# A mixture of experts' low up products in opposite row halves, with mask rows placed by DMA

## What was changed

The low part of an up product now uses 64 rows: rows 0 to 63 for even experts, 64 to 127 for odd ones. `K2` holds four copies of the activations' low operand in each half (two VectorE copies of 64x4x512), and row 0 of each half, for each of the four experts, is the expert's mask, written there by a DMA from a new tile `MS`. The bias b1 moves from the product into the gelu. All four low products of a half of the experts follow their four high ones. `turn_masks` moves ahead of the second four low products, and ScalarE's copy of the masks ahead of the last four gelus. VectorE's copies stand behind the masks; the moments are split in two. `down_bias` reads `MS`.

```diff
+            def place_masks(i, par):
+
+                sp.wait_ge(f1.xh_ready, i + 1)
+                sp.wait_ge(f1.m2_ready, i + 1)
+                for h in range(2):
+                    a = D + h * (NEXP1 // 2)
+                    sp.dma_start(f32(K2[h * D:h * D + 1, par, :, :]),
+                                 f32(MS[a:a + NEXP1 // 2, par, :])).then_inc(f1.rows_in[par], 16)
+
             def store(i, par):
+                if has(i + 1):
+                    place_masks(i + 1, 1 - par)
                 sp.wait_ge(f1.h_done, i + 1)
                 sp.dma_start(out_rows[bass.ds(i, 1), :, :, :].rearrange("a p t d -> (a p) t d"),
                              hb(i)).then_inc(stored, 16)
 
+            place_masks(0, 0)
             sweep(sp, store)
             sp.wait_ge(stored, 16 * NSEQ)
...
-                sc_.activation(K2[D:D + 3 * NEXP1, par, :], bank[1][D:D + 3 * NEXP1, :],
+                sc_.activation(MS[D:D + 3 * NEXP1, par, :], bank[1][D:D + 3 * NEXP1, :],
                                ACT.Copy).then_inc(f1.m2_ready, 1)
 
             def first_masks():
...
                 act.wait_ge(f1.u_ps, i * NEXP1 + (e + 1))
                 if not known(i) or i >= 1:
                     act.wait_ge(f1.down_ps, i * NEXP1 + (e - 7))
-                sc_.activation(G[:, e, :], bank[UP[e % 4]][:, :], ACT.Gelu).then_inc(f1.gelu_ready, 1)
+                sc_.activation(G[:, e, :], bank[UP[e % 4]][:, :], ACT.Gelu,
+                               bias=w("b1t")[:, e:e + 1]).then_inc(f1.gelu_ready, 1)
 
             def ffn1(i, par, lane):
                 for e in range(4):
...
                 if not known(i) or i >= 1:
                     evac_o(f1, a1, bank[6 - par], i - 1, 1 - par)
                 high_on(f1, a1, None, 3, i + 3, 1 - par, (lane + 3) % LANES)
+                if has(i + 1):
+                    masks(i + 1, 1 - par)
                 for e in range(4, NEXP1):
                     gelu(i, e)
-                if has(i + 1):
-                    masks(i + 1, 1 - par)
                 if has(i + 2):
                     evac_x(f1, i + 2, (lane + 2) % LANES)
...
-                v.tensor_scalar(MK[:, :, D:D + NEXP1], took[:, :, 0:NEXP1], TAKEN / 2, -1.0,
+                v.tensor_scalar(MK[:, :, D:D + NEXP1].rearrange("p t (b a) -> p t b a", b=2),
+                                took[:, :, 0:NEXP1].rearrange("p t (a b) -> p t b a", b=2), TAKEN / 2, -1.0,
                                 ALU.is_lt, ALU.mult).then_inc(gate_chain, 1)
                 v.tensor_scalar(MK[:, :, D + NEXP1:D + 3 * NEXP1].rearrange("p t (a e) -> p t a e", a=2),
                                 took[:, :, 0:NEXP1].unsqueeze(2).to_broadcast([P, NT, 2, NEXP1]), TAKEN / 2, None,
                                 ALU.is_gt).then_inc(f1.mk_ready, 1)
 
-            def copy_xh(i, par, lane):
+            def copy_xh(i, par, lane, h):
 
                 dve.wait_ge(f1.x2_ready, i + 1)
                 if not known(i) or i >= 2:
-                    dve.wait_ge(f1.b2_ps, i - 1)
                     dve.wait_ge(f1.u_ps, i * NEXP1 - NEXP1)
-                v.tensor_copy(K2[0:D, par, :], f32(X2[high_rows(par), lane, :])).then_inc(f1.xh_ready, 1)
+                ins = v.tensor_copy(K2[h * D:h * D + D, par, :, :],
+                                    f32(X2[high_rows(par), lane, :]).unsqueeze(1).to_broadcast([D, NEXP1 // 2, SEQ]))
+                if h == 1:
+                    ins.then_inc(f1.xh_ready, 1)
 
             def first_gate():
-                copy_xh(0, 0, lane_of(3, 0))
+                copy_xh(0, 0, lane_of(3, 0), 0)
+                copy_xh(0, 0, lane_of(3, 0), 1)
                 gate_sum(0)
                 gate_sort(0, lambda: None)
                 gate_choose(0, lambda: None)
...
             def ffn1(i, par, lane):
                 if has(i + 1):
                     gate_sum(i + 1)
-                    gate_sort(i + 1, lambda: copy_xh(i + 1, 1 - par, (lane + 1) % LANES))
-                    gate_choose(i + 1, lambda: moments_on(f1, None, i + 5, 1 - par))
+                    gate_sort(i + 1, lambda: moments_on(f1, None, i + 5, 1 - par, range(2)))
+                    gate_choose(i + 1, lambda: moments_on(f1, None, i + 5, 1 - par, range(2, NT)))
                     gate_masks(i + 1)
+                    copy_xh(i + 1, 1 - par, (lane + 1) % LANES, 0)
+                    copy_xh(i + 1, 1 - par, (lane + 1) % LANES, 1)
                 if not known(i) or i >= 1:
                     add_back(f1, i - 1)
                 moments_end_on(f1, a1, None, i + 5, 1 - par)
...
-                if e == 0:
-                    pe.wait_ge(f1.xh_ready, i + 1)
-                    pe.wait_ge(f1.m2_ready, i + 1)
                 if e >= 4:
                     pe.wait_ge(f1.gelu_ready, i * NEXP1 + (e - 3))
                 elif not known(i) or i >= 1:
...
                 a = e * HID
                 o = bank[UP[e % 4]][:, :]
                 mm(o, WH[:, a:a + HID], X2[:, lane, :], start=True, stop=False)
-                mm(o, WL[0:D + 2 * NEXP1, a:a + HID], K2[0:D + 2 * NEXP1, par, :], start=False, stop=True)\
-                    .then_inc(f1.u_ps, 1)
+
+            def up_low(i, par, e):
+
+                if e == 0:
+                    pe.wait_ge(f1.xh_ready, i + 1)
+                    pe.wait_ge(f1.rows_in[par], 16 * i + (32 - 16 * par))
+                rows = slice(e % 2 * D, e % 2 * D + D)
+                mm(bank[UP[e % 4]][:, :], WL[rows, e * HID:e * HID + HID], K2[rows, par, e // 2, :],
+                   start=False, stop=True).then_inc(f1.u_ps, 1)
 
             def down_bias(i, par):
 
                 if not known(i) or i >= 2:
                     pe.wait_ge(f1.ot_ready, i - 1)
-                rows = D + 3 * NEXP1
+                pe.wait_ge(f1.m2_ready, i + 1)
                 for h in range(2):
-                    last = mm(bank[5 + par][:, 0:HALF], BH[0:rows, h, :], K2[0:rows, par, h * HALF:(h + 1) * HALF],
+                    last = mm(bank[5 + par][:, 0:HALF], BH[D:P, h, :], MS[D:P, par, h * HALF:(h + 1) * HALF],
                               start=(h == 0), stop=False)
                 last.then_inc(f1.b2_ps, 1)
 
...
                     up(i, par, lane, e)
                 if has(i + 1):
                     gate_scores(i + 1, (lane + 1) % LANES)
+                for e in range(4):
+                    up_low(i, par, e)
                 if not known(i) or i >= 1:
                     for e in range(4, NEXP1):
                         down(i - 1, 1 - par, e)
                 for e in range(4, NEXP1):
                     up(i, par, lane, e)
-                down_bias(i, par)
                 if has(i + 1):
                     turn_masks(i + 1, 1 - par)
+                for e in range(4, NEXP1):
+                    up_low(i, par, e)
+                down_bias(i, par)
                 if not known(i) or i >= 1:
                     turn_back(f1, a1, i - 1, 1 - par)
                 for e in range(4):
```

More of the change, by code:

```diff
@@ L42 @@
 LOWER, FUSE, FUSED, NORM = 15, 17, 20, 14
-CONSTS = 10
-HIGHS, LOWS = 5, 6
+CONSTS = 11
+HIGHS, LOWS = 5, 8
 FIXED = 5
@@ L67 @@
          ("cq0", 1), ("ck0", 1), ("cq1", 1), ("ck1", 1), ("cv", 1),
-         ("c0", 2 * (D + 1)), ("b2", D), ("b2low", 1), ("w2", NEXP1 * D),
+         ("c0", 2 * (D + 1)), ("b2", D), ("b2low", 1), ("b1t", NEXP1), ("w2", NEXP1 * D),
          ("wo0", D), ("bo0", 1), ("ws", NLAY0 * WROW)]
@@ L137, in __init__ @@
         self.xh_ready = sem(f"{tag}_xh_ready")
+        self.rows_in = [sem(f"{tag}_rows_in0"), sem(f"{tag}_rows_in1")]
         self.g_ps = sem(f"{tag}_g_ps")
@@ L254, in tower_kernel @@
         X2 = sb("X2", [P, LANES, SEQ], F32R)
-        K2 = sb("K2", [P, 2, SEQ], F32R)
+        K2 = sb("K2", [P, 2, NEXP1 // 2, SEQ], F32R)
+        MS = sb("MS", [P, 2, SEQ], F32R)
         QH = sb("QH", [P, 2, SEQ], F32R)
@@ L300, in max_column, with low_half @@
             return nmax[:, 0, t:t + 1] if par == 0 else odd_max[:, t, D:D + 1]
+        def low_half(ap, h):
+            return ap.rearrange("p (e a n) -> p a e n", a=2, n=HID)[:, h, :, :]
         def over(ap, n):
@@ L404, in _ @@
             pl.memset(R1[:, :], 0.0).then_inc(consts_set, 1)
+            pl.memset(f32(MS[:, :, :]), 0.0).then_inc(consts_set, 1)
             pool.wait_ge(tables_in, 16)
@@ L542, in _ @@
                 embed(i)
-            sc_.activation(WL[D:P, 0:WIDE].rearrange("p (e n) -> p e n", e=NEXP1),
-                           w("ident")[D:P, D:D + NEXP1].unsqueeze(2).to_broadcast([P - D, NEXP1, HID]),
-                           ACT.Copy, scale=-OFF).then_inc(high_set, 1)
             for i in range(EARLY + HIGHS + 2, NSEQ - 2):
                 embed(i)
+                if i == FUSE + 1:
+                    act.wait_ge(low_set, LOWS)
+                    for h in range(2):
+                        row = h * D
+                        sc_.activation(low_half(WL[row:row + 1, 0:WIDE], h),
+                                       w("ident")[row:row + 1, row:row + 1].unsqueeze(2)
```

(25 more changed lines are left out.)

## What the kernel has to compute

```python
gate_scores = x @ Wg + bg
_, idx = jax.lax.top_k(gate_scores, K)          # K = 2
mask = jax.nn.one_hot(idx, E, dtype=x.dtype).sum(axis=-2)
h = jax.nn.gelu(jnp.einsum('td,edh->teh', xf, W1) + b1[None], approximate=False)
y = jnp.einsum('teh,ehd->ted', h, W2) + b2[None]
out = jnp.einsum('ted,te->td', y, mf)
```

## The kernel as it stood

| what | value |
|---|---|
| time, median of 3 | 860.69 us (858.93 to 860.75) |
| the profiled execution: time, span | 858.19 us, 856.2 us |
| busy share of the span, PE / DVE / ACT / POOL | 96% / 65% / 67% / 50% |
| PE busy from 640 to 800 us | 160.00 of 160 us |
| granted TensorE clock in every stretch | 1.00 |
| VectorE's add back of one sequence (L912), ScalarE's gelu (L664) | 0.42 us, 0.60 us |
| starts of neighbouring up products at 708.15, 708.38, 708.62, 708.85 us | 0.23 us apart |

### One profiled run, no edit

One profiled execution on the slowest core, in us unless ns is written; L12 is line 12 of the kernel. 1 busy time (PEld: TensorE's weight loads), 2 busy tenths in 40 slices (PEclk: granted clock), 3 DMA queues, 4 the chain that ended last, 5 costly groups with the idle time before them and its releaser, 6 DMA issues.

```text
span 856.2 us, 21473 instructions
## 1 busy us (share of the span) xinstructions
PE 824.3 (96%) x6167; PEld 583.7 (68%) x6170; DVE 556.6 (65%) x2533; ACT 573.3 (67%) x1197; POOL 432.0 (50%) x603
## 2 busy tenths in 40 slices
PE   5889999999979999999999999899999999999998
PEld 4766666666656676666666667677777777777775
DVE  6867888888758899977888887643344434334321
ACT  2577777777756666577777777666666566666654
POOL 3445565565578888656566566433323323332300
PEclk9999999999999999999999999999999999999999
DMA  7100000000012222100000000000000000000000
GB/s 243 48 3 1 2 0 0 0 1 1 13 39 72 70 69 75 39 2 1 2 0 0 0 1 2 1 8 13 20 14 13 19 12 12 15 16 13 14 19 20
DMA packets 29201, 19.06 MB, mean 22 GB/s; under 512 B 18514, under 2 KB 28370, under 8 KB 29138
## 3 DMA queue, kind: packets, MB, share of 16 engines
q1 hardware_dynamic: 29138, 18.26, 8.1%
HBM read 13.99 MB, written 4.26 MB: 21 GB/s over the span
## 4 chain that ended last, share of the span: by engine, by line
PE 63%; DVE 5%; issue 2%; ACT 1%; DVEq 1%; POOL 0%; ACTq 0%; POOLq 0%
PE bank L1375 14%; PE bank L1355 8%; PE bank L1188 7%; PE bank L1356 7%; PE bank L1082 4%; PE bank L1176 4%; PE bank L1266 4%; PE bank L1168 3%; PE bank L1107 2%; PE bank L1114 2%; PE bank L1275 1%; PE bank L1126 1%; PE bank L1332 1%; DVE F L904 1%; DVE WC L890 1%
## 5 line engine op out<-in xcount | busy, mean ns | idle before, releaser
L435 POOL TENSOR_TENSOR rstd<-VE,half 128x4 f32<-128x4 f32 x128 | 130.3, 1018 | 210.0 <-DVE VE L777 210.0
L454 POOL TENSOR_TENSOR XS<-XN,XS 128x252 fp32r<-128x252 f32 x128 | 97.5, 762 | 152.1 <-ACT XS L507 152.1
L608 ACT ACTIVATE PT<-bank 128x512 f32<-128x512 f32 x256 | 132.2, 603 | 25.5 <-PE bank L1176 25.5
L664 ACT ACTIVATE PT<-bank 128x512 f32<-128x512 f32 x256 | 132.2, 604 | 5.9 <-PE bank L1356 5.2
L1188 PE MATMUL bank<-PT,XN 128*64 128x256 f32 x1024 | 124.2, 385 | 1.7
L1375 PE MATMUL bank<-PT,W 128*64 128x256 f32 x1024 | 124.5, 385 | 0.0
L554 ACT ACTIVATE X<-bank 128x512 fp32r<-128x512 f32 x128 | 75.6, 591 | 60.6 <-PE bank L1082 59.8
L1188 PEld LDWEIGHTS bank<-PT,XN 128*64 128x64 f32 x1024 | 73.3, 137 | 50.4 <-ACT PT L608 26.9
L1355 PE MATMUL bank<-X,WH 128*128 128x512 f32 x256 | 107.4, 419 | 0.1
L1356 PE MATMUL bank<-K,WL 80*128 80x512 f32 x256 | 101.2, 395 | 0.0
L576 ACT ACTIVATE OT<-bank 128x256 f32<-128x256 f32 x96 | 36.9, 384 | 91.3 <-PE bank L1375 50.3
(11 more groups left out here) (151 smaller groups left out, 1548.9 us busy)
## 6 DMA issues: line engine op xcount, KB each, us to landing
WR<-experts SPq DMA_DIRECT2D x64, 129.0 KB, 2.1
out<-H SPq DMA_DIRECT2D x32, 128.0 KB, 2.0
IDB<-ids_rows SPq DMA_DIRECT2D x6, 512.0 KB, 6.8
W<-pack SPq DMA_DIRECT2D x5, 252.5 KB, 3.5
PDB<-pos_rows SPq DMA_DIRECT2D x4, 128.0 KB, 3.1
W<-pack SPq DMA_DIRECT2D x1, 251.5 KB, 4.6
W<-pack SPq DMA_DIRECT2D x1, 160.0 KB, 2.6
W<-pack SPq DMA_DIRECT2D x1, 83.0 KB, 2.6
```

The costliest lines, as they stand in the source:

```text
L435: pl.tensor_tensor(rstd[:, par, :], VE[:, par, :], half[:, :], ALU.pow).then_inc(sigma_done, 1)
L454: pl.tensor_tensor(XS[:, par, :, b + 1:b + D], XN[:, lane, :, 1:D], f32(XS[:, par, :, a + 1:a + D]), ALU.subtract).then_inc(s.xs_ready, 1)
L608: sc_.activation(PT[:, par, kt, :], bank[SCORE[kt]][:, :], ACT.Exp, scale=SCALE).then_inc(s.e_ready, 1)
L664: sc_.activation(G[:, e, :], bank[UP[e % 4]][:, :], ACT.Gelu).then_inc(f1.gelu_ready, 1)
```

## Forecast, written ahead of the run

TensorE was taken to bound the mixture: 9.1 us a sequence falls to 8.2, plus 0.4 us of loop waiting, to 8.6; 0.5 us x 31 = 15 us gained, less 1 to 2 at entry, gives 847 us (833 to 862).

## On the chip

New time over old: 1.0085, so slower.

The changed kernel takes 867.35 us (median of 4, 867.15 to 868.19) against 860.72 us before; the ratio is 1.0085, 95% interval 1.0071 to 1.010. It is slower by 6.6 us; 847 us was forecast. The profiled execution took 867.37 us with a span of 865.2 us, 9.0 us more than before's span, in part because the execution profiled before was its kernel's fastest.

A forecast was written before the change was run, and what follows sets the result against it.

The forecast's parts named there:

- eight low products fill four slots, 0.94 us less a sequence: Mixture, TensorE: opposite-half products start together, so eight low products take four slots of 0.23 us; at most 30 us saved.
- the loop: Mixture, VectorE and SyncE: masks, copies, add back, store, transfers allow the next low product 9.0 us after the gate scores.
- The base of 9.1 us a sequence: Mixture before the change: TensorE has no gap; 352 down products in 100 us, 32 to a sequence, make 9.1 us.
- the loop's excess: Mixture: low product allowed after 9.0 us, TensorE there after 8.2 us; about half the excess paid, 0.4 us a sequence.
- The strongest way to the other side: Mixture: copies 1.7 us each, transfers landing 3.3 us after add back; loop 10.3 us, period 9.25 us, kernel 866 us.
- The entry: Start of the mixture: the copies and first transfers are not hidden, costing 1 to 2 us.
- ScalarE stays off the path: Mixture: ScalarE's eight gelus, masks and evictions fit in about 6 us a sequence.

## Afterwards

### Why the prediction was wrong

The main cause: the half-height products free much less of TensorE than was forecast, 0.38 us a sequence and not 0.94, and the new mask transfers, issued on SyncE behind the store of an older sequence, then take all of it back. Unhindered, a sequence takes 8.94 us in place of 9.32 us, which is 12 us over 32 sequences. With nothing but the transfers moved ahead of SyncE's wait for the add back, the kernel fell from 867.35 to 854.90 us: their place costs 12 us. With them in their place a sequence takes 9.36 us on average, no less than before, and what the change loses elsewhere, above all 3.5 us at the entry into the mixture, makes the kernel slower by 6.6 us.

- The step that failed: "eight low products fill four slots, 0.94 us less a sequence". The pairs do run at once: with every group of four low products issued twice in a row, a group grew from 0.66 to 1.12 us, 0.23 us a pair. But TensorE pays for each change between whole and half height. With every low product and the bias product over all 128 rows the sequence took 9.47 us, so the halves are worth 9.47 - 8.94 = 0.53 us. Of the 0.41 us that are missing, the way into the two half-height groups takes about 0.27 us (0.16 and 0.11 us), and the way back 0.15 us: the transposition behind the half-height bias product took 0.37 us where it had taken 0.23 us. Besides, 9.47 us is 0.15 us over the kernel before: the new order, with the low products in groups of their own, costs that. 0.53 - 0.15 = 0.38 us is what was left of 0.94. Over 32 sequences that is 18 us of the miss of 20 us. (The groups and the turn back lie on TensorE's part of the loop described below, so without these prices the loop too would have been shorter, by an estimate as much.)
- The trace of the kernel before already held such a price, and it was not read. The forecast rested on two attention products in opposite halves that start at the same instant. The chain of waits there, behind four products of full height (L1168), gives the first half-height pair (L1176) 0.42 us and the later pairs 0.23 us:

```profile
503.94 0.92 PE bank L1168 x4
504.86 0.42 PE bank L1176
...
505.29 0.23 PE bank L1176
```

- The base of 9.1 us a sequence was taken from a count of products in a window of 100 us; the distance between two transpositions is 9.32 us. It moved the forecast of the difference only through the loop's excess.
- The path that the forecast had wrong is the loop. It was to run from the gate scores over the gate masks, the copies, the add back and the store to the mask transfers, 9.0 us, of which 0.8 us were too long for TensorE and half of that paid. In the changed kernel the chain of waits has no mask and no copy in it: it runs from the low products over TensorE to the turn back (5.24 us), then over the add back, the store and the transfers (4.01 us), 9.25 us in one sequence and 9.53 us in the next. Counted as the forecast did, from the gate scores to the next low product, it is 10.0 us (703.5 to 713.52 us). The copies took 1.3 us each, as estimated, and ended 1.05 us before the add back, which waited for TensorE's turn back and ended 0.5 us later than forecast; from there to the low product it was 3.45 us where 3.0 had been summed. That the loss came out at 0.42 us a sequence (9.36 us in the steady part against 8.94), just the 0.4 us forecast, is luck: another path and another excess.
- The strongest way to the other side that was named ended at 866 us with a period of 9.25 us, close to what was measured, but by copies of 1.7 us each and a gain of the full four slots. Only its transfers, 3.3 us behind the add back, came out (3.45 us).
- The entry was forecast at 1 to 2 us and is 3.5 us. The copies stood ahead of the first gate sum, TensorE was idle for 2.86 us in place of 0.78 us, and the granted clock then fell to 0.50, that is 1.2 GHz. The attention products there took 5.29 us, not 3.60. With the copies behind the first gate masks the gap was 0.77 us and they took 3.60 us again.
- That ScalarE stays off the path was right: none of its waits appears in the chain of the steady part, although each gelu with a bias of its own takes 688 ns, 603 ns before.
- The two profiled executions differ by 9.0 us, and 3.2 us of these lie ahead of the mixture, where the changed kernel has two stretches at half clock that the profiled execution of the kernel before does not have. One, from 247 us on, costs 1.5 us and need not be the change's: TensorE stands idle for 2.92 us just ahead of it in both kernels, and the clock fell there in five of the seven profiled kernels. Of 15 later executions of the kernel before, the four with a mean granted clock of 1.000 took 858.3 to 859.0 us and the eleven with 0.995 to 0.998 took 859.8 to 862.2 us, so it too seems to lose time at half clock in most executions. The other stretch, from 32 us on in the embedding, costs the rest, 1.7 us. It follows a gap of 2.18 us where the kernel before has one of 1.19 us, but a kernel with the same embedding code and the same gap kept its clock there and reached attention only 0.2 us later than before. How often the clock falls there, and so how much of this belongs to the 6.6 us between the medians, stays open.

### What to carry to other kernels

A pair of products in opposite row halves costs one slot, but here each change between whole and half height cost TensorE 0.1 to 0.2 us: group many half-height products, and leave no half-height product alone between full ones. Before forecasting a saving from such pairs, read what a whole group of them costs, not only that two start at once. When an engine is full and the change frees some of it, look for the loop that is next: here a transfer was put behind a wait for something two sequences older, and one call moved on SyncE was worth 12 us. Follow the chain of waits all the way round before adding up a loop. Work that hides in the steady part of a stage is bare at its entry, and an idle TensorE there can be followed by products at half clock.

### What the runs showed of the hardware

The granted clock fell to 0.50 at the entry gap of 2.86 us in the changed kernel, and at the same place in the three kernels that kept the copies ahead of the first gate sum. In the two changed kernels with a gap of 0.8 us, and in the kernel before, it did not fall there. The six changed kernels then have two more gaps, 1.6 and 0.8 us; at the second of these it fell to 0.50 in two of them: in one of the two with the short entry gap (from 559 us on) and in the one with only the transfers issued first (from 561 us on). And all seven kernels have a gap of 2.92 us near 244 us: in five the clock fell to 0.50 within the gap or up to 1.4 us behind it, in the kernel before and one other it stayed at 1.00. So the entry gap was followed by half clock each of four times, a gap as long elsewhere five times in seven, and the shorter ones twice in six. The length of the idle stretch alone does not tell whether the clock falls.

The 64x2048 copy on VectorE took 1.21 to 1.23 us in 54 of the 64 cases of the changed kernel: all those in which no GpSimd operation was running when it began, also the 29 in which one began while the copy ran. Ten copies began while a GpSimd operation was running, and nine of them took 1.54 to 1.74 us. GpSimd's multiply of 128x252 took up to 1.59 us where 0.61 us is its median. The Trainium skill, "SBUF — State Buffer", section "SBUF: two separate sides", tells of a port pair that VectorE's two-port operations and GpSimd hold one at a time, the other one blocking. This case's trace agrees: a copy that began at 698.37 us, 0.12 us after a GpSimd multiply, took 1.68 us, and GpSimd's next multiply, begun at 698.93 us within that copy, took 1.59 us.
